# Transposes and logits ahead of the value sums, choice of experts behind the rotation, block table from running mask sums

### Which function is being tuned?

```python
x = _layernorm(x + _L0_attn_ref(x, ...))        # attention over 1024 rows
x = _layernorm(x + _L0_ffn_ref(x, ...))         # gated feed-forward, int8 weights
x = _layernorm(x + _L1_attn_ref(x, ...))        # 16 heads of 16, attention between the HEADS of one row
x = _layernorm(x + _L1_ffn_ref(x, ...))         # 64 experts, 8 per row, and a shared one
# L1 attention
q = apply_rope(q, inv_freq); k = apply_rope(k, inv_freq)
scores = jnp.einsum('bshd,bstd->bsht', q, k) / jnp.sqrt(jnp.float32(HD))
weights = jax.nn.softmax(scores, axis=-1)
attn = jnp.einsum('bsht,bstd->bshd', weights, v).reshape(b, s, HIDDEN)
return attn @ wo.T
# L1 experts
logits = x @ gate_w.T
topv, topi = jax.lax.top_k(logits, TOP_K)
rw = jax.nn.softmax(topv, axis=-1)
```

### What was edited?

It reorders TensorE's work inside a slot, moves the steps best and rank from 20 to 17 and place and index from 22 to 20, and begins the table at step 23 instead of 27. GpSimd made the value products of four of the sixteen heads; one of the four goes to VectorE (`VALUE_POOL` 4 to 3). The running sum of masks no longer contains the base, which gets a matmul of its own, and the block table takes its counts from the last running sum instead of from all 16 masks.

```diff
@@ -667,11 +667,11 @@
     "project_qk": 0, "rotate": 1, "rope_out": 1, "score0": 1, "score1": 2, "score_dve": 2, "sum0": 3, "sum_dve": 4, "sum1": 5, "lower": 5,
     "exp": 5, "project_v": 6, "v_out": 6, "normalize": 6, "value_dve": 7, "value_pool": 7, "values0": 8, "values1": 9, "a_out": 10,
     "output": 10, "statistics": 13, "power": 13, "scale": 15, "turn_x": 16, "x_out": 16, "logits": 16, "logits_out": 16, "stage": 17,
-    "best": 20, "rank": 20, "place": 22, "index": 22, "scatter0": 23, "gate": 23, "scatter1": 27,
+    "best": 17, "rank": 17, "place": 20, "index": 20, "scatter0": 23, "gate": 23, "scatter1": 27,
 }
 LAST = 27
 SPACING = 8
-TABLE_AT = LAST
+TABLE_AT = 23
 
 BANKS = {"qk": 0, "xT": 1, "logit": 1, "rank": 1, "prob": 1, "v": 0, "table": 1, "aT": 2, "o": 2}
 ALONE = 3
@@ -685,7 +685,7 @@
 
 
     SCORE_POOL = 8
-    VALUE_POOL = 4
+    VALUE_POOL = 3
     SCATTER_FIRST = 4
 
     def __init__(self, k, c, X, XH, XL, ident, half, cos, sin, wh, wl, wo, router, banks, more_banks, x_split, consts, xs, cleared_rows):
@@ -774,7 +774,7 @@
         i = self.place(kind, t)
         return self.banks[i] if i < 3 else self.more_banks[i - 3]
 
-    PE_ORDER = ("project_qk", "table", "values0", "turn_x", "logits", "values1", "rank", "output", "project_v")
+    PE_ORDER = ("project_qk", "turn_x", "logits", "values0", "rank", "values1", "table", "output", "project_v")
 
     def _bank_order(self):
 
@@ -879,20 +879,21 @@
         pe.wait_ge(self.masked, t + 1)
         self.wait_bank(pe, "rank", t)
         rank = self.bank("rank", t)[:, 0:EXPERTS]
+        pe.matmul(rank, self.ones[:], self.base[:], start=True, stop=False)
         if t:
-            pe.wait_ge(self.counted_on, t)
-        pe.matmul(rank, self.ones[:], self.before[:, t % 2, :] if t else self.base[:], start=True, stop=False)
+            if t > 1:
+                pe.wait_ge(self.counted_on, t)
+            pe.matmul(rank, self.ones[:], self.before[:, t % 2, :] if t > 1 else self.mask[:, 0, :], start=False, stop=False)
         pe.matmul(rank, self.tri[:], self.mask[:, t, :], start=False, stop=True).then_inc(self.rank_ready, 1)
 
     def _table(self, pe):
         t = self.T - 1
         bank = self.bank("table", t)
         self.wait_bank(pe, "table", t)
-        for u in range(self.T):
-            pe.matmul(bank[0:EXPERTS, 0:1], self.mask[:, u, :], self.ones[:, 0:1], start=u == 0, stop=u == t)
-        for u in range(self.T):
-            mm = pe.matmul(bank[:, 448:448 + EXPERTS], self.ones[:], self.mask[:, u, :], start=u == 0, stop=u == t)
-        mm.then_inc(self.counted, 1)
+        pe.wait_ge(self.counted_on, self.T)
+        total = self.before[:, self.T % 2, :]
+        pe.matmul(bank[0:EXPERTS, 0:1], total, self.ones[:, 0:1], start=True, stop=True)
+        pe.matmul(bank[:, 448:448 + EXPERTS], self.ones[:], total, start=True, stop=True).then_inc(self.counted, 1)
         pe.wait_ge(self.blocks_ready, 1)
         pe.matmul(bank[0:EXPERTS, 1:2], self.upper[:], self.blocks[:], start=True, stop=True).then_inc(self.cum_ready, 1)
         pe.wait_ge(self.over_ready, 1)
@@ -977,13 +978,13 @@
         for t, steps in tiles:
             if "power" in steps:
                 self.norm.power(pool, t)
-            if "rank" in steps and t + 1 < self.T:
+            if "place" in steps and t >= 1:
                 pool.wait_ge(self.masked, t + 1)
-                if t >= 1:
+                if t >= 2:
                     pool.wait_ge(self.counted_on, t)
                     pool.wait_ge(self.rank_ready, t)
-                nc.gpsimd.tensor_tensor(self.before[:, (t + 1) % 2, :], self.before[:, t % 2, :] if t else self.base[:], self.mask[:, t, :],
-                                        ALU.add).then_inc(self.counted_on, 1)
+                nc.gpsimd.tensor_tensor(self.before[:, (t + 1) % 2, :], self.before[:, t % 2, :] if t > 1 else self.mask[:, 0, :], self.mask[:, t, :],
+                                        ALU.add).then_inc(self.counted_on, 2 if t == 1 else 1)
             if "value_pool" in steps:
                 pool.wait_ge(self.normed, t + 1)
                 pool.wait_ge(self.v_out, t + 1)
```

### What does the profiler show before the change?

How to read it: one execution, slowest core, us unless ns; L and a number is a source line. 1 busy time by engine, 2 the same in 40 slices (tenths; PEclk the granted TensorE clock), 3 DMA queues, 4 the chain that set the end, 5 groups by cost and what they waited for, 6 DMA issues and landing times.

```text
span 1013.0 us, 15667 instructions
## 1 busy us (share of the span) xinstructions
PE 808.5 (80%) x5064; PEld 681.2 (67%) x5064; DVE 583.7 (58%) x1362; ACT 359.7 (36%) x816; POOL 497.1 (49%) x530
## 2 busy tenths in 40 slices
PE   5999999998988666676777666689988888886394
PEld 4888887765765565666666555588877777775373
DVE  5545554276465777776677776236565655433184
ACT  4333332433222211111121121415655655655251
POOL 0000102352122576676677776533777777777331
PEclk9999999999999778788787877769999999999698
DMA  6099920000000531111111111144999999991594
GB/s 205 2 332 325 352 72 0 12 1 1 1 0 1 169 136 47 42 53 53 42 43 42 53 53 43 67 143 145 383 372 355 319 321 301 313 315 46 202 372 173
DMA packets 90851, 149.56 MB, mean 148 GB/s; under 512 B 15544, under 2 KB 70795, under 8 KB 88722
## 3 DMA queue, kind: packets, MB, share of 16 engines
q1 hardware_dynamic: 75410, 114.89, 34.3%
q0 software_dynamic: 15360, 33.67, 9.0%
HBM read 87.37 MB, written 69.50 MB: 155 GB/s over the span
## 4 chain that ended last, share of the span: by engine, by line
PE 32%; POOL 17%; issue 17%; DVE 16%; DMA 10%; ACT 3%; POOLq 0%; ACTq 0%; SPq 0%; DVEq 0%
DMA results<-sb_y_block,sb_result_places 8%; DVE bank L1060 6%; POOL rows L1005 5%; POOL results L1383 5%; PE attention_o L389 4%; PE attention_s L362 4%; PE bank L520 4%; PE bank L1407 3%; POOL sb_prod L975 3%; PE bank L538 3%; POOL sb_pv L994 3%; PE bank L843 2%; PE bank L1296 2%; PE bank L1311 2%; PE bank L1281 1%
## 5 line engine op out<-in xcount | busy, mean ns | idle before, releaser
L1383 POOL DMA_INDIRECT results<-sb_y_block,sb_result_places x192 | 189.3, 986 | 86.1 <-issue 46.6
L843 PE MATMUL bank<-sb_ident,sb_pv 128*128 128x128 f32 x1024 | 146.5, 311 | 31.0 <-DVE sb_pv L1098 25.9
L843 PEld LDWEIGHTS bank<-sb_ident,sb_pv 128*128 128x128 f32 x1024 | 142.6, 226 | 40.7 <-DVE sb_pv L1098 39.2
L1005 POOL DMA_INDIRECT rows<-sb_rows_to_send,sb_row_index x128 | 125.5, 981 | 36.8 <-issue 35.7
L975 POOL TENSOR_TENSOR sb_prod<-sb_rope 128x1024 f32<-128x1024 f32 x32 | 74.8, 2357 | 92.9 <-ACT sb_rope L923 92.9
L1351 DVE TENSOR_TENSOR sb_inter_ffn<-sb_inter_ffn,bank 64x256 f32<-64x256 f32 x208 | 88.1, 424 | 38.0 <-ACT sb_inter_ffn L1329 32.2
L1296 PE MATMUL bank<-sb_gated_ffn,sb_w_block 128*128 128x128 f32 x768 | 104.1, 280 | 0.0
L1296 PEld LDWEIGHTS bank<-sb_gated_ffn,sb_w_block 128*128 128x128 f32 x768 | 95.9, 196 | 0.1
L1311 PE MATMUL bank<-sb_w_block,sb_inter_ffn 64*128 64x128 f32 x768 | 69.8, 301 | 27.5 <-DVE sb_inter_ffn L1351 26.4
L1338 ACT COPY sb_y_block<-bank 128x256 f32<-128x256 f32 x192 | 62.1, 375 | 70.1 <-DMA results<-sb_y_block,sb_result_places 37.2
L1311 PEld LDWEIGHTS bank<-sb_w_block,sb_inter_ffn 64*128 64x128 f32 x768 | 51.3, 189 | 41.7 <-DVE sb_inter_ffn L1351 32.5
(11 more groups left out here) (222 smaller groups left out, 1632.2 us busy)
## 6 DMA issues: line engine op xcount, KB each, us to landing
rows<-sb_zero SPq DMA_DIRECT2D x4, 6168.0 KB, 46.0
sb_w_block<-in_experts SPq DMA_DIRECT2D x128, 192.0 KB
sb_x_block<-rows SPq DMA_DIRECT2D x128, 128.5 KB
sb_w_block<-in_experts SPq DMA_DIRECT2D x32, 384.0 KB
sb_x_block<-rows SPq DMA_DIRECT2D x32, 257.0 KB
sb_prod<-results SPq DMA_DIRECT2D x8, 1024.0 KB, 5.7
sb_pv<-results SPq DMA_DIRECT2D x8, 1024.0 KB, 7.8
results<-sb_y_block,sb_result_places POOLq DMA_INDIRECT x192
```

What stands on the lines that cost most here:

```text
L843: mm = pe.matmul(self.bank("aT", t)[:, P * kc:P * kc + P], self.pv[:, g, 8 * kc:8 * kc + 8, :].rearrange("p h n -> p (h n)"), self.ident[: ...
L1005: pool.indirect_dma_start(self.xs[:], bass.IndirectOffsetOnAxis(self.idx[:, t, kk:kk + 1], 0), self.stage[:, t % 2, kk, :], None).then_inc ...
L1383: pool.indirect_dma_start(self.z[:], bass.IndirectOffsetOnAxis(self.to[:, r, blk:blk + 1], 0), self.yev[:, r, blk, :], None, bounds_check= ...
```

### What were the times without the change?

| | |
|---|---|
| time, median of 3 | 1013.82 us |
| profiled execution: its own time | 1014.86 us |
| profiled execution: span | 1013.0 us |
| TensorE matmul busy | 808.5 us, 80% |
| VectorE busy | 583.7 us, 58% |
| ScalarE busy | 359.7 us, 36% |
| GpSimd busy | 497.1 us, 49% |
| mean granted TensorE clock | 0.901 |

### What was expected?

The prediction took a queue order, with no engine full, to bound the sixteen-tile stage: 2.8 us less in about 13 tiles (36 us), table 1 us or less, clock 6 us, giving 972 us, range 948 to 990.

### Faster or slower?

Run time went down by 2.8%.

| | before | after |
|---|---|---|
| time, median of 4 | 1013.48 us (1012.41 to 1016.35) | 985.89 us (981.69 to 987.95) |
| ratio to before, 95% interval | | 0.9718 (0.9681 to 0.9756) |
| span of the profiled execution | 1013.0 us | 984.2 us |
| mean granted TensorE clock | 0.901 | 0.907 |

The change makes the kernel 27.6 us faster, 2.8%. The forecast was 41.8 us faster, to 972 us; the measured time lies inside the stated range.

A forecast was written before the change was run, and what follows sets the result against it.

The forecast's parts named there:

- this mechanism: Attention and routing stage: transposes queued behind values0 delay the next rope copy; VectorE waits 6.29 us, GpSimd 5.23 us.
- A new loop: Tiles after the change: value products to statistics 15.3 us, on to the next value products' end, 20.8 us in all.
- VectorE's own chain: Attention and routing tiles after the change: some 18 us a tile, so it no longer sets the pace.
- what one tile costs before: Attention and routing stage before the change: the tile repeats every 23.56 us, read between two rope copies.
- The 6 us added for the clock: values0 on TensorE: shorter gaps could let it run at the high clock, up to 2.6 us less a tile.
- place: Between statistics and the end of the next value products: place leaves this stretch, 0.45 us less a tile.
- the exponential leaving the path: Between statistics and the end of the next value products: the exponential is already done, 0.6 us less a tile.
- rank (0.7): TensorE between values0 and values1: rank adds 0.7 us to the way from value products to statistics.
- the thirteenth head on VectorE: Value products: VectorE takes thirteen instead of twelve of sixteen heads, 0.3 us more a tile.
- the shorter table: Block table at the end of the stage: it lies behind the scatters and brings 1 us or less.
- The way to a slower time: VectorE waits for logits on low-clock TensorE; with later value sums, tiles lengthen half a microsecond: 1021 us; slower 0.04.

### Why the kernel became faster, and by less than forecast

**The main cause is one queue order.** In the attention and routing stage ScalarE copies the transposes of one tile ahead of the rope copy of the next one, and both score products wait for that rope copy. Before, TensorE did half of the value sums (values0, 5 to 7 us in most tiles) ahead of those transposes, so VectorE stood 31.8 us in six tiles, 5.3 us each. With the transposes and logits ahead of values0, and nothing else changed, the kernel takes 985.68 us, against 985.89 with the whole change and 1013 before. With everything but that order it takes 1007.74. The prediction named this mechanism, and it held.

**A new loop takes over, as predicted.** The forecast had the rope copy come some 5.5 us earlier and said that not all of it would be gained, because values0 and values1 (the two halves of the value sums) would end later and release the statistics late: 15.3 us from the end of the value products to the statistics, then to the end of the next ones, 20.8 us in all. Measured after: 482.28 to 497.31 is 15.03 us, 497.31 to 502.66 is 5.35 us, together 20.4. VectorE's new wait stands where it was expected, at the statistics, 3.1 us a tile. That this loop runs through TensorE was shown by filling TensorE's idle time with matmuls whose result nobody reads: from the end of the value products to the statistics it was 12.06 us and not 15.03, the tiles came to 17.4 us and the kernel to 957.33 us. It also shows that VectorE's own chain, which the forecast put at some 18 us, is no longer than 17.4.

**The step that missed most in the tiles: what one tile costs before.** The forecast took 23.56 us from a single tile and multiplied the difference by 13. The thirteen distances before are 21.4, 22.3, 23.3, 23.4, 22.3, 22.3, 23.7, 22.0, 22.3, 22.0, 22.5, 22.0 and 24.3 us, a mean of 22.59. The tile that was read was one of the long ones. 13 x 0.97 = 12.6 us of the forecast gain never existed. It was partly hidden by the new loop, which came out shorter than the 20.8 us of the forecast: 20.4 us in most tiles and 17.4 in the first distance, where values0 took 3.79 us, a mean of 20.09, so 13 x 0.71 = 9.2 us. The account of the profiled spans: 35.9 us forecast for the tiles (13 x 2.76), less 12.6, plus 9.2, is 32.5 us; less 2.1 us lost by tile 2 and 1.6 us behind tile 15 it is the 28.8 us measured.

**The 6 us added for the clock did not come.** The hope was that shorter idle gaps would let values0 run at the high clock. TensorE's two gaps of before, 3.4 and 2.3 us a tile (the second right before values0), became one of 3.8 us ahead of the transposes, and the granted clock over six tiles was 0.83 against 0.82. Values0 took 5.5 to 6.4 us in twelve of the fourteen tiles from tile 2 on, while values1 took 3.79. In the six middle tiles it even became longer, a mean of 6.23 us against 5.60 before. The gap itself had to be filled: with that done the granted clock was 1.00 over six tiles and the kernel took 28.6 us less, of which 24.7 us can be seen in this stage. The Trainium skill, "TensorE: Matmul & The Clock Gate", section "HAM oscillation — how this bites in real kernels", tells of a loop whose waits (for DMA, in its case) throttle the array again, so that each burst starts cold; the trace agrees, with 6.13 us behind a gap of 4.00 us and 3.79 us behind one of 0.72.

**The rest of the change cancels inside the loop.** The forecast credited place (reading each row's rank) and the exponential leaving the path (1.05 us a tile) and charged rank (0.7) and the thirteenth head on VectorE (0.3). Those terms hold: from statistics to the end of the value products it is 5.35 us with the whole change and 6.10 with the order alone, and from there to the statistics 15.03 against 14.27. Sums of 20.38 and 20.37 us. Once the order is changed, the earlier best (choice of experts), rank and place and the head that went to VectorE are worth nothing together. The single term that was tested, that head, costs 0.26 us a tile: with four heads on GpSimd again it is 5.10 us and not 5.35 from the statistics to the end of the value products, and the kernel takes 979.05 us. So the moves without the head would be worth some 0.3 us a tile; no run has them without the table's new place.

**The table was sized wrongly.** The forecast gave the shorter table 1 us or less of gain. Its place at step 23 is a loss: begun there it makes TensorE wait 7.01 us for a running sum that GpSimd makes behind eight scatters (transfers that it issues to send rows to the experts), and the shared-expert steps stand behind it. Begun at step 27, with the same running sum, the kernel takes 980.72 us and the routed blocks begin 2.9 us sooner. The forecast took the end for bound by the scatters; these 2.9 us lie on a path through TensorE's shared-expert steps.

**The way to a slower time did not happen.** The forecast named VectorE waiting for the logits ahead of its score products, and a tile half a microsecond longer. VectorE does wait for them, 2.8 us in the six tiles, but not on the loop that sets the pace: its choice of experts ahead of the score products costs it 0.2 us behind the rope copy (485.84 for GpSimd's products, 486.02 for VectorE's), and VectorE stands idle 3.1 us later in the tile.

Tile 2 begins its value products 2.1 us later in the changed kernel. This is not shown to come from the change: the first statistics of the first layer, far ahead of anything that it touches, already came at 66.2 for 63.6 us, and at 62.9 us in the kernel that has the whole change and the filler.

What stays open: why these starts differ, and where the rest of the 5.2 us that the table's place is worth lies. The head on GpSimd and the table at step 27 were not tried together.

### What carries over to other kernels?

In a pipeline in which every engine has a fixed queue, look for a small producer queued behind a large one (here 0.4 us of transposes behind 5 to 7 us of sums) whose consumer's queue also holds the next tile's start; moving the small one ahead needs one line. Then close the loop again with the large one in its later place, because the gain ends where that loop takes over. Before multiplying by a number of tiles, take the distance between the first and the last of them, not the one tile that was read: here that alone was 12.6 of 41.8 us.

### What did the runs show of the hardware?

TensorE's clock is worth more than its busy time tells. Over six tiles TensorE was busy 92.90 of 122.00 us at a granted clock of 0.83, which is time at 1.2 GHz in part of each tile and at 2.4 GHz in the rest. With 14 matmuls (3.42 us) more per tile the granted clock was 1.00, which is 2.4 GHz throughout, and the same thirty-two matmuls of values0 went from 6.13 to 3.79 us, two transposes from 0.65 to 0.44, four matmuls of the logits from 1.11 to 0.66. More work on the engine that set the pace made ten tile distances 29.1 us shorter together. In the last tile, where the 14 matmuls did not fit into idle time and took 4.99 us, it made the distance 4.4 us longer.

The clock also accounts for part of why tiles of one kernel differ. Before, the distances went from 21.4 to 24.3 us with the same instructions in each. values0 took 5.19 and 5.46 us in two tiles of 22.3 us, and 6.58 and 6.74 us in tiles of 23.4 and 23.7 us, with the low clock lasting for more of it. It does not account for the longest distance, 24.3 us, in which values0 took 4.69 us.
